# A graph and expert kernel on Trainium2: four edge columns of a block instead of two are picked on chip

## The chip, the core and the metric

The kernel runs on one core of one Trainium2 chip, as one launch. The metric is the device time of that launch in microseconds, the median of several runs; 3595.81 us for the kernel before (three runs, 3595.11 to 3597.74). Engines are named as in the profile: PE (TensorE), DVE (VectorE), ACT (ScalarE), POOL (GpSimd), SP (SyncE).

## What is computed

The reference, cut to what matters here:

```python
x = x + segment_sum((layernorm(x) @ W.T + b)[dst], src)           # graph layer: 6250 nodes, 200000 edges
z = layernorm(x)                                                  # 6250 x 256
h = z @ W_gat                                                     # 16 features: 4 heads x 4 experts
e = leaky_relu(a_src[src2] + a_dst[dst2], 0.2)                    # 131072 edges and one loop per node
alpha = softmax of e over the edges with the same dst2
agg = segment_sum(h[src2] * alpha, dst2) + b_gat                  # the router
scores = layernorm(agg).reshape(M, 4, 4).mean(1); top 2 of 4 experts, weights w by softmax
out = sum over experts e of g_e * (gelu(z @ W1[e] + b1[e]) @ W2[e] + b2[e])     # 256 -> 512 -> 256
x = x + out
```

Everything is float32. The graph layer, the sorts and the final sum are not touched by the change.

## The kernel before, in words

The program first sorts edges and does the graph layer; from about 2185 us on comes the **router and expert stage**, which is where the change lies. Two streams of work run beside each other in it.

**Experts.** The 49 tiles of 128 nodes are worked through in chunks: chunk 0 has one tile (`REST`), chunks 1 to 12 have 4 tiles (`CHT`). For each of the 4 experts e of a chunk PE does the "up" product in four parts f = 0 to 3 (L1112, into two banks in turn), ACT makes gelu of each part (L908), and PE does the "down" product for the tiles n = 0 to 3 (L1130), each closed by a product of a row of ones with the bias `b2s` (L1131, float32, one row of weights). ACT then copies the four tiles out of PSUM (L917), and SP stores them.

**Router blocks.** The sorted edges lie as 1073 columns of 128 edges, cut into 36 blocks of 30 columns (`GW`; the last has 23), three blocks to a chunk: block k belongs to chunk i and expert e with k = 3(i - 1) + e, e = 0 to 2; expert 3 has no block. A column needs, for each of its edges, the 24 numbers of a node's row in the table. POOL fetches them by one indirect DMA per column (L722, `gather_block`), into a ring of three blocks; it may refill a slot when the block three before has been stored. The last `PICKS` columns of a block are not gathered but picked on chip, during the block before:

- DVE writes a one-hot matrix of the low index digit for each of these columns (`low_hot`, L1655), PE transposes them (L1122), ACT copies them back (L912).
- PE multiplies the one-hot with the table, which lies in SBUF as 50 x 24 numbers per partition (`pick`, L1101: three products of 512, 512 and 176 columns into one PSUM area `ps_pick`).
- DVE masks the 50 rows by the high digit (L1632, `products`) and sums over the 50 (L1637), in `choose`.

There is one `ps_pick`, so each pick waits on `rows_chosen` until every choose before it is done, and each choose waits for its pick. Picks and chooses thus form one serial chain, numbered j * PICKS + m (column m for block j + 1).

What DVE does for block k, in `router_block`, in order: `low_hot` for block k + 1; choose(k - 1, m) for m = 1 and up; wait for the gathered columns; copy the picked rows in (L1663); the scores and running maxima (L1665 to L1682); choose(k, 0); wait for ACT's Exp of this block (`block_exp`); scale and scan (L1686 to L1699), after which the block is stored.

ACT's queue is in order too: its Exp for block k (L921) stands behind the copy of expert e's output (L917), which waits for the last down product of that expert. The gelu of the next expert stands behind that Exp.

Where PE does the picks is written by hand into `expert_chunk`: column 0 for block j + 1 after down tile n = 1 of expert e; column 1 after up part f = 1 of the following expert that has a block. For e = 2 the following one is expert 0 of the next chunk, since `rest` leaves expert 3 out.

Of the kernel before, what the change touches and what calls it, by code (L numbers as in the profile page):

```python
# [6 lines left out]
BF16 = mybir.dt.bfloat16  # L7
# [68 lines left out]
def gnn_ffn_kernel(nc, x, src, dst, gnn_W, gnn_b, W_gat, att_src, att_dst, b_gat, ln_gamma, ln_beta,  # L76
# [55 lines left out]
    BLOCK_WAITS = 9  # L132
    PICKS = 2
    PREPS = GG * NCH - 2
# [5 lines left out]
    with ctx:  # L140
# [9 lines left out]
        def sb(name, shape, dt=F32):  # L150
            return ctx.enter_context(nc.sbuf_tensor(name, shape, dt))
# [82 lines left out]
        onehot = mid[:, :].rearrange("p (r t c) -> p r t c", r=RING, t=WIN)  # L234
        scratch = sb("scratch", [P, 64 * HQ // 2 + P * HQ // 2 + (RAW_W[1] + 1) // 2])
        oh_hi = scratch[:, 0:64 * HQ // 2].bitcast(BF16).rearrange("p (q c) -> p q c", q=HQ)
        oh_lo = scratch[:, 64 * HQ // 2:(64 + P) * HQ // 2].bitcast(BF16).rearrange("p (q c) -> p q c", q=HQ)
        junk = scratch[:, (64 + P) * HQ // 2:].bitcast(BF16)[:, 0:RAW_W[1]]
        products = scratch[:, 0:NBP * ROW].rearrange("p (n f) -> p n f", f=ROW)
        picked_rows = scratch[:, NBP * ROW:NBP * ROW + PICKS * ROW].rearrange("p (m f) -> p m f", f=ROW)  # L240
# [68 lines left out]
        b1s = sb("b1s", [P, EXP, FC])  # L309
        b2s = sb("b2s", [1, EXP, D])  # L310
        tails_t = step_iota[0:NS, 0:4 * P].rearrange("p (a c) -> p a c", a=4)
        run_m = sb("run_m", [NS, P + 1])
# [51 lines left out]
        gat_in = [s(f"gat_in{g}") for g in range(GG)]  # L364
        low_ready, low_turned, low_copied = s("low_ready"), s("low_turned"), s("low_copied")
        rows_picked, rows_masked, rows_chosen = s("rows_picked"), s("rows_masked"), s("rows_chosen")
        xc_in, up_done, act_done, down_done, y_copied = (s("xc_in"), s("up_done"), s("act_done"),
# [130 lines left out]
        def _(sp):  # L498
# [117 lines left out]

            load_chunk(NCH * CHT, REST)
            expert_outputs(0, NCH * CHT, REST, 0, False)
            with sp.Fori(1, NCH) as i:
# [327 lines left out]
        def _(pe):  # L947
# [156 lines left out]
            def expert_chunk(i, tiles, first, picks=(), rest=()):  # L1104
                T = tiles * P
                pe.wait_ge(xc_in, 16 * i + 16)
                for e in range(EXP):
                    for f in range(FC):
                        if not (first and e == 0 and f < 2):
                            pe.wait_ge(act_done, (i * EXP + e) * FC + f - 1)  # L1110
                        for k in range(KC):
                            last = nc.tensor.matmul(bank(f % 2)[:, 0:T], w1s[:, e, k, f * P:(f + 1) * P],  # L1112
                                                    xc[:, 0:tiles, k * P:(k + 1) * P], start=(k == 0), stop=(k == KC - 1))
                        last.then_inc(up_done, 1)
                        if f == 1 and e in rest:
                            for m in range(1, PICKS):
                                pick((i - 1) * GG + e - 1, m)
                    j = (i - 1) * GG + e
# [8 lines left out]
                    for n in range(tiles):  # L1127
                        y = ps[:, 1024 + n * D:1024 + (n + 1) * D]
                        for f in range(FC):
                            nc.tensor.matmul(y, hidden[:, e % 2, f, n * P:(n + 1) * P], w2s[:, e, f, :], start=(f == 0), stop=False)  # L1130
                        last = nc.tensor.matmul(y, ones[0:1, :], b2s[0:1, e, :], start=False, stop=True)  # L1131
                        if n == tiles - 1:
                            last.then_inc(down_done, 1)
                        if n == 1 and e in picks:
                            pe.wait_ge(low_copied, j + 1)
                            pick(j, 0)

# [34 lines left out]
        def _(dve):  # L1172
# [425 lines left out]
            normalise(UNITS - 1, 0, False)  # L1598

            done(V.tensor_scalar(last_counts[:, 0:1], last_counts[:, 64:65], -1.0, None, ALU.mult))  # L1600
            done(V.tensor_tensor(counts, counts, last_counts, ALU.add))
# [271 lines left out]
```

## Time and profile before

| what | value |
|---|---|
| median of three runs | 3595.81 us |
| the profiled execution, its own time | 3594.31 us |
| its span, first to last instruction | 3592.3 us |
| mean granted PE clock | 0.873 |
| PE busy over the span | 2634.5 us (73%) |
| DVE busy | 2379.4 us (66%) |
| ACT busy | 1433.7 us (40%) |
| POOL busy | 2564.5 us (71%) |

All times of the trace are microseconds from the start of the span. The span lacks 2.0 us of the execution's time, at its ends; a time worked out from the trace is one of the profiled execution, which lies 1.5 us under the median. Busy time of POOL leaves out the issuing of its DMAs. An engine's timeline gives the start and the length of runs of instructions, and in brackets the idle time before with what ended it; with pipelined products the distance of two starts, not the length, tells what one of them takes from the engine.

### The profile page before, as it was taken

The page shows a single profiled execution, that of the slowest core. Times are in us where ns is not written, and L with a number is a line of the kernel's source. Part 1 is how long each engine was busy: PE and PEld are TensorE (multiplying, and loading weights), DVE is VectorE, ACT ScalarE, POOL GpSimd, SP SyncE. Part 2 cuts the span into 40 slices and gives each one's busy share as a digit, 9 for nine tenths or more (in the row PEclk, how much of TensorE's full clock was granted, in tenths as well). Part 3 has the DMA queues.
Part 4 walks back from the last instruction along what each step waited for, and adds up shares of the span by engine and source line. Part 5 has one row for each costly group of instructions (what it writes and reads, how often), then busy time and mean ns, then how long its engine had stood idle before and what let it go on. Part 6 is the DMA issues. An engine that isn't in the chain of part 4 may idle for free.

```text
span 3592.3 us, 51654 instructions
## 1 busy us (share of the span) xinstructions
PE 2634.5 (73%) x9057; PEld 1616.7 (45%) x9057; DVE 2379.4 (66%) x5884; ACT 1433.7 (40%) x4275; POOL 2564.5 (71%) x2692
## 2 busy tenths in 40 slices
PE   3776776777677676766766666998888888888856
PEld 2444444444444444444444444554444444444425
DVE  8767788887767777777777755565555555555546
ACT  5357666655444444444444422222222222222224
POOL 2467777777777777777777776777777777777761
PEclk8889899988887888888788886999999999999978
DMA  5134444444444444444444443221222222122246
GB/s 162 48 98 116 116 115 116 113 112 116 116 116 116 115 116 116 116 115 115 116 116 114 127 115 115 55 52 41 46 47 46 47 46 45 41 46 47 46 141 252
DMA packets 181279, 346.05 MB, mean 96 GB/s; under 512 B 48988, under 2 KB 113637, under 8 KB 181072
## 3 DMA queue, kind: packets, MB, share of 16 engines
q0 software_dynamic: 108832, 237.35, 26.5%
q1 hardware_dynamic: 70976, 105.23, 8.2%
q8 instruction: 82, 1.34, 0.2%
q14 instruction: 125, 1.02, 0.1%
q10 hardware_dynamic: 1264, 1.11, 0.1%
HBM read 283.33 MB, written 60.17 MB: 96 GB/s over the span
## 4 chain that ended last, share of the span: by engine, by line
POOL 39%; DMA 25%; issue 18%; DVE 7%; PE 5%; SPq 4%; ACT 2%; DVEq 0%; POOLq 0%; ACTq 0%
POOL big L722 26%; DMA gathered<-h_d,big 24%; POOL gathered L707 11%; SPq L555 4%; PE ps L1066 3%; POOL big L739 1%; ACT scratch L783 1%; PE ps L987 1%; DVE big L1515 1%; DVE big L1201 1%; DVE big L1202 1%; DVE big L1241 1%; DVE big L1814 1%; DVE big L1242 0%; DVE big L1231 0%
## 5 line engine op out<-in xcount | busy, mean ns | idle before, releaser
L707 POOL DMA_INDIRECT gathered<-h_d,big x1564 | 1484.0, 949 | 492.3 <-issue 276.3
L1066 PE MATMUL ps<-gathered,mid 128*128 x3512 | 1267.8, 496 | 575.3 <-SPq L552 337.6
L722 POOL DMA_INDIRECT big<-tab_d,big x1005 | 952.0, 947 | 306.3 <-issue 306.3
L1066 PEld LDWEIGHTS ps<-gathered,mid 128*128 128x128 f32 x3512 | 716.6, 226 | 945.6 <-issue 819.2
L1515 DVE TENSOR_TENSOR big<-big,ps 128x280 f32 x878 | 387.7, 442 | 368.9 <-PE ps L1066 354.8
L772 ACT ACTIVATE ps<-big 128x576 f32<-128x576 f32 (+3 forms) x342 | 222.2, 650 | 656.4 <-DVEq L1555 593.5
L1112 PE MATMUL ps<-late,weights 128*128 128x512 f32 (+1 forms) x832 | 391.4, 618 | 102.8 <-ACT gathered L908 96.0
L1492 DVE SCALAR_TENSOR_TENSOR mid<-ps,big,step_rows 128x256 f32<-128x256 f32 x878 | 415.1, 473 | 38.0 <-DVE big L1202 21.8
L1130 PE MATMUL ps<-weights,gathered 128*128 128x256 f32 x1568 | 387.3, 390 | 27.7 <-ACT gathered L908 27.7
L864 ACT ACTIVATE scratch<-digit_axis,big 128x128 bf16<-128x128 f32 x1024 | 395.5, 386 | 0.0
L863 ACT ACTIVATE scratch<-digit_axis,big 128x64 bf16<-128x64 f32 x1024 | 341.3, 333 | 32.9 <-PE ps L1072 32.8
L1130 PEld LDWEIGHTS ps<-weights,gathered 128*128 128x128 f32 x1568 | 283.5, 190 | 115.3 <-ACT gathered L908 48.7
L1501 DVE BATCH_NORM_STATS2 big<-big x580 | 247.8, 427 | 103.0 <-DVE big L1202 32.0
L1112 PEld LDWEIGHTS ps<-late,weights 128*128 128x128 f32 x832 | 161.2, 208 | 287.1 <-issue 172.1
L917 ACT ACTIVATE mid<-ps 128x1024 f32<-128x1024 f32 (+1 forms) x52 | 50.6, 974 | 568.8 <-PE ps L1131 568.8
L1201 DVE TENSOR_TENSOR big<-big,ps 128x576 f32<-128x576 f32 (+3 forms) x342 | 249.8, 730 | 12.7 <-ACT ps L772 12.0
L1202 DVE TENSOR_TENSOR big<-big,ps 128x576 f32<-128x576 f32 (+3 forms) x342 | 249.6, 730 | 0.0
L1632 DVE SCALAR_TENSOR_TENSOR scratch<-iota_c,stats,ps 128x1200 f32<-128x1200 f32 x68 | 99.3, 1460 | 216.3 <-PE ps L1101 216.3
L908 ACT ACTIVATE gathered<-ps,b1s 128x512 f32<-128x512 f32 (+1 forms) x208 | 133.8, 661 | 260.0 <-PE ps L1112 259.1
L1101 PE MATMUL ps<-late,step_iota 128*128 128x512 f32 (+1 forms) x408 | 170.0, 557 | 64.5 <-DVE scratch L1637 64.5
L1637 DVE TENSOR_REDUCE scratch<-scratch 128x24 f32<-128x1200 f32 x68 | 206.4, 3035 | 2.3
L858 ACT ACTIVATE step_rows<-big 128x2 f32 x878 | 165.5, 190 | 69.6 <-DVE mid L1492 52.4
(317 smaller groups left out, 2362.9 us busy)
## 6 DMA issues: line engine op xcount, KB each, us to landing
gathered<-h_d,big POOLq DMA_INDIRECT x1564, 2.8
y_d<-mid SPq DMA_DIRECT2D x48, 512.0 KB, 2.8
big<-tab_d,big POOLq DMA_INDIRECT x1005
sums_d<-big SPq DMA_DIRECT2D x35, 360.0 KB, 2.4
weights<-y_d SPq DMA_DIRECT2D x12, 1024.0 KB, 9.0
h_d<-gathered SPq DMA_DIRECT2D x25, 280.0 KB, 2.2
xT_d<-gathered SPq DMA_DIRECT2D x25, 256.0 KB, 2.0
big<-in_x SPq DMA_DIRECT2D x3, 2048.0 KB, 10.1
```

Of the source, the lines that this page charges most:

```text
L707: nc.gpsimd.indirect_dma_start(gathered[:, n % RING, t, :], None, h_d[:, :], bass.IndirectOffsetOnAxis(ap=tile_cols[c][:, at:at + 1], axis ...
L722: nc.gpsimd.indirect_dma_start(edge_ring[:, g, q, :], None, tab_d[:, :], bass.IndirectOffsetOnAxis(ap=gat_slot[:, g, q:q + 1], axis=0)).th ...
L863: nc.scalar.activation(oh_hi[:, q % HQ, :], digit_axis[:, 0:64], ACT.Sign, bias=dig_hi[:, q:q + 1])
L864: nc.scalar.activation(oh_lo[:, q % HQ, :], digit_axis[:, :], ACT.Sign, bias=dig_lo[:, q:q + 1]).then_inc(digit_ready, 1)
L1066: last = nc.tensor.matmul(ps_step[k % PRING], onehot[:, k % RING, t, :], flat[:, bass.ds(slot + t * DX, DX)], start=(t == 0), stop=(t == W ...
L1112: last = nc.tensor.matmul(bank(f % 2)[:, 0:T], w1s[:, e, k, f * P:(f + 1) * P], xc[:, 0:tiles, k * P:(k + 1) * P], start=(k == 0), stop=(k ...
L1130: nc.tensor.matmul(y, hidden[:, e % 2, f, n * P:(n + 1) * P], w2s[:, e, f, :], start=(f == 0), stop=False)
L1201: V.tensor_tensor(tlo, lo, hi, ALU.min)
L1202: last = V.tensor_tensor(thi, lo, hi, ALU.max)
L1492: V.scalar_tensor_tensor(out=onehot[:, k % RING, :, :], in0=ps_iota.unsqueeze(1).to_broadcast([P, WIN, P]), scalar=block_base[:, k:k + 1], ...
L1501: V.bn_stats(nodes[:, bass.ds(last_col[0] + DX, 6)], nodes[:, bass.ds(last_col[0], D)]).then_inc(stats_in, 1)
L1515: V.tensor_tensor(nodes[:, bass.ds(col, DX)], nodes[:, bass.ds(col, DX)], ps_step[k % PRING], ALU.add).then_inc(step_added, 1)
```

## The change

Four edits, in one diff:

- `PICKS` goes from 2 to 4: each block but the first and the last takes 4 columns from picks, and POOL gathers 26 instead of 28. `low_hot`, its transposes, their copy, `picked_rows` and `step_iota` grow with it.
- The picks stand at 4 places: columns 0 and 1 after down tiles n = 1 and n = 3 of expert e, columns 2 and 3 after up parts f = 1 and f = 3 of the following expert that has a block. The code of `choose` and its places on DVE stay: column 0 inside the block, columns 1 to 3 at the start of the next.
- `products` is laid out feature by feature (24 x 50), so that L1637 sums consecutive numbers; the masking L1632 now writes with a step of 50 numbers (200 bytes).
- The bias `b2` is split by DVE into three bfloat16 terms (five instructions after the normalising loop, on one partition of 1024 numbers), SP moves them to three partitions (three DMAs, waited for by PE once, before the first bias product), and the bias product takes three rows of bfloat16 instead of one of float32.

```diff
--- before.py
+++ after.py
@@ -130,7 +130,9 @@
     block_width = lambda i, g: LAST_W if i == NCH - 1 and g == GG - 1 else GW
     assert (E2 + P * MARKS) % P == 0 and 0 < LAST_W <= GW
     BLOCK_WAITS = 9
-    PICKS = 2
+    PICKS = 4
+    PICKS_DOWN = {1: 0, 3: 1}
+    PICKS_UP = {1: 2, 3: 3}
     PREPS = GG * NCH - 2
     NODE_PARTS = (0, 16, NB)
     NS = FEAT + HEADS
@@ -232,11 +234,12 @@
         hidden = flat[:, 0:2 * FC * CHT * P].rearrange("p (s f c) -> p s f c", s=2, f=FC)
         mid = sb("mid", [P, RING * WIN * P])
         onehot = mid[:, :].rearrange("p (r t c) -> p r t c", r=RING, t=WIN)
-        scratch = sb("scratch", [P, 64 * HQ // 2 + P * HQ // 2 + (RAW_W[1] + 1) // 2])
+        scratch = sb("scratch", [P, max(64 * HQ // 2 + P * HQ // 2 + (RAW_W[1] + 1) // 2, 3 * EXP * D // 2)])
         oh_hi = scratch[:, 0:64 * HQ // 2].bitcast(BF16).rearrange("p (q c) -> p q c", q=HQ)
         oh_lo = scratch[:, 64 * HQ // 2:(64 + P) * HQ // 2].bitcast(BF16).rearrange("p (q c) -> p q c", q=HQ)
         junk = scratch[:, (64 + P) * HQ // 2:].bitcast(BF16)[:, 0:RAW_W[1]]
-        products = scratch[:, 0:NBP * ROW].rearrange("p (n f) -> p n f", f=ROW)
+        b2_parts = scratch[0:1, 0:3 * EXP * D // 2].bitcast(BF16).rearrange("p (a e c) -> p a e c", a=3, e=EXP)
+        products = scratch[:, 0:NBP * ROW].rearrange("p (f n) -> p n f", n=NBP)
         picked_rows = scratch[:, NBP * ROW:NBP * ROW + PICKS * ROW].rearrange("p (m f) -> p m f", f=ROW)
         yst = mid[:, :].rearrange("p (s n c) -> p s n c", s=2, n=CHT)
         step_iota = sb("step_iota", [P, max(C_STEPS[1], 2 * PICKS * P, 4 * P)])
@@ -308,6 +311,7 @@
         w2s = weights[:, EXP * KC * HID:].rearrange("p (e k f) -> p e k f", e=EXP, k=FC)
         b1s = sb("b1s", [P, EXP, FC])
         b2s = sb("b2s", [1, EXP, D])
+        b2_terms = sb("b2_terms", [3, EXP, D], BF16)
         tails_t = step_iota[0:NS, 0:4 * P].rearrange("p (a c) -> p a c", a=4)
         run_m = sb("run_m", [NS, P + 1])
         run_s = sb("run_s", [NS, P + 1])
@@ -363,6 +367,7 @@
         slot_ready, gathers_begun = s("slot_ready"), s("gathers_begun")
         gat_in = [s(f"gat_in{g}") for g in range(GG)]
         low_ready, low_turned, low_copied = s("low_ready"), s("low_turned"), s("low_copied")
+        b2_split, b2_in = s("b2_split"), s("b2_in")
         rows_picked, rows_masked, rows_chosen = s("rows_picked"), s("rows_masked"), s("rows_chosen")
         xc_in, up_done, act_done, down_done, y_copied = (s("xc_in"), s("up_done"), s("act_done"),
                                                          s("down_done"), s("y_copied"))
@@ -615,6 +620,9 @@
 
 
             load_chunk(NCH * CHT, REST)
+            sp.wait_ge(b2_split, 1)
+            for a in range(3):
+                sp.dma_start(b2_terms[a:a + 1, :, :], b2_parts[:, a, :, :]).then_inc(b2_in, 16)
             expert_outputs(0, NCH * CHT, REST, 0, False)
             with sp.Fori(1, NCH) as i:
                 expert_outputs(i, (i - 1) * CHT, CHT, i * CHT, True)
@@ -1112,9 +1120,8 @@
                             last = nc.tensor.matmul(bank(f % 2)[:, 0:T], w1s[:, e, k, f * P:(f + 1) * P],
                                                     xc[:, 0:tiles, k * P:(k + 1) * P], start=(k == 0), stop=(k == KC - 1))
                         last.then_inc(up_done, 1)
-                        if f == 1 and e in rest:
-                            for m in range(1, PICKS):
-                                pick((i - 1) * GG + e - 1, m)
+                        if e in rest and f in PICKS_UP:
+                            pick((i - 1) * GG + e - 1, PICKS_UP[f])
                     j = (i - 1) * GG + e
                     if e in picks:
                         pe.wait_ge(low_ready, j + 1)
@@ -1128,12 +1135,14 @@
                         y = ps[:, 1024 + n * D:1024 + (n + 1) * D]
                         for f in range(FC):
                             nc.tensor.matmul(y, hidden[:, e % 2, f, n * P:(n + 1) * P], w2s[:, e, f, :], start=(f == 0), stop=False)
-                        last = nc.tensor.matmul(y, ones[0:1, :], b2s[0:1, e, :], start=False, stop=True)
+                        if first and e == 0 and n == 0:
+                            pe.wait_ge(b2_in, 3 * 16)
+                        last = nc.tensor.matmul(y, ones_bf[:, :], b2_terms[:, e, :], start=False, stop=True)
                         if n == tiles - 1:
                             last.then_inc(down_done, 1)
-                        if n == 1 and e in picks:
+                        if e in picks and n in PICKS_DOWN:
                             pe.wait_ge(low_copied, j + 1)
-                            pick(j, 0)
+                            pick(j, PICKS_DOWN[n])
 
             expert_chunk(0, REST, True)
             expert_chunk(1, CHT, False, range(GG), range(1, GG))
@@ -1596,6 +1605,12 @@
                 for par in range(2):
                     normalise(2 * i + par, par, False)
             normalise(UNITS - 1, 0, False)
+
+            dve.wait_ge(w2_in, 16 * (4 + 3 * EXP))
+            for a in range(2):
+                done(V.tensor_copy(b2_parts[:, a, :, :], b2s[:, :, :]))
+                done(V.tensor_tensor(b2s[:, :, :], b2s[:, :, :], b2_parts[:, a, :, :], ALU.subtract))
+            V.tensor_copy(b2_parts[:, 2, :, :], b2s[:, :, :]).then_inc(b2_split, 1)
 
             done(V.tensor_scalar(last_counts[:, 0:1], last_counts[:, 64:65], -1.0, None, ALU.mult))
             done(V.tensor_tensor(counts, counts, last_counts, ALU.add))
```

How the rows move. First PE, in the loop over chunks, from the last bias product of expert 0 to the pick after part f = 1 of expert 1 (L1131 is the bias product, L1112 an up part, L1101 a pick). Before:

```order
L1131 MATMUL ps<-b2s,ones 128x256
L1110 REGISTER_ALU
L1112 MATMUL ps<-late,weights 128x512 x4
L1097 REGISTER_ALU
L1101 MATMUL ps<-late,step_iota 128x512 x2
L1101 MATMUL ps<-late,step_iota 128x176
```

And now, the same stretch (L1140, L1120, L1109 are the same products):

```order
L1140 MATMUL ps<-b_terms,ones_bf 128x256
L1105 REGISTER_ALU
L1109 MATMUL ps<-late,step_iota 128x512 x2
L1109 MATMUL ps<-late,step_iota 128x176
L1118 REGISTER_ALU
L1120 MATMUL ps<-late,weights 128x512 x4
L1105 REGISTER_ALU
L1109 MATMUL ps<-late,step_iota 128x512 x2
L1109 MATMUL ps<-late,step_iota 128x176
```

A pick, with its own wait, now stands between the last down tile and the first up part; the one after part f = 1 stays.

Then PE a little further on, parts f = 2 and f = 3 of expert 1 and the transposes (L1122). Before:

```order
L1110 REGISTER_ALU
L1112 MATMUL ps<-late,weights 128x512 x2
L1110 REGISTER_ALU
L1112 MATMUL ps<-late,weights 128x512 x2
L1120 REGISTER_ALU
L1122 MATMUL ps<-ident,step_iota 128x128 x2
```

And now (L1129 are the transposes):

```order
L1118 REGISTER_ALU
L1120 MATMUL ps<-late,weights 128x512 x2
L1118 REGISTER_ALU
L1120 MATMUL ps<-late,weights 128x512 x2
L1105 REGISTER_ALU
L1109 MATMUL ps<-late,step_iota 128x512 x2
L1109 MATMUL ps<-late,step_iota 128x176
L1127 REGISTER_ALU
L1129 MATMUL ps<-ident,step_iota 128x128 x4
```

Another pick has come between part f = 3 and the transposes, which are four instead of two.

Last DVE, at the start of a block in the loop, from the last `low_hot` on (L1655; L1632 and L1637 are a choose, L1663 is the copy of the picked rows). Before:

```order
L1655 TENSOR_SCALAR step_iota<-iota_c,stats 128x128
L1630 ISA
L1632 ISA
L1632 SCALAR_TENSOR_TENSOR scratch<-iota_c,stats,ps 128x1200
L1637 TENSOR_REDUCE scratch<-scratch 128x24
L1660 ISA
L1662 REGISTER_ALU
L1663 COPY big<-scratch 128x48
```

And now (L1670; L1647 with L1652):

```order
L1670 TENSOR_SCALAR step_iota<-iota_c,stats 128x128
L1645 ISA
L1647 ISA
L1647 SCALAR_TENSOR_TENSOR scratch<-iota_c,stats,ps 128x50x24
L1652 TENSOR_REDUCE scratch<-scratch 128x24
L1645 REGISTER_ALU
L1647 ISA
L1647 SCALAR_TENSOR_TENSOR scratch<-iota_c,stats,ps 128x50x24
L1652 TENSOR_REDUCE scratch<-scratch 128x24
L1645 REGISTER_ALU
L1647 ISA
```

One choose ahead of the block's own work has become three, each with its wait for a pick: behind these rows the third one follows, and only then the copy, of 96 numbers instead of 48.

## Rows read from the trace of the kernel before

**Rows 1.** Groups by line, POOL: count, then busy us, mean ns, idle before.

```profile
L722 POOL DMA_INDIRECT big<-tab_d,big x1005 | 952.0, 947 | 306.3 <-issue 306.3
```

**Rows 2.** Timeline of PE, steady chunk: start us, length, product, idle before.

```profile
2838.57 0.69 PE L1131 MATMUL ps<-b2s,ones 1*128 1x256 f32 x2
...
2846.84 3.70 PE L1112 MATMUL ps<-late,weights 128*128 128x512 f32 x8
2850.37 2.18 PE L1101 MATMUL ps<-late,step_iota 128*128 128x512 f32 x6
2852.39 3.60 PE L1112 MATMUL ps<-late,weights 128*128 128x512 f32 x8
...
2856.76 1.99 PE L1130 MATMUL ps<-weights,gathered 128*128 128x256 f32 x8 [0.56 <-ACT gathered L908]
...
2868.97 3.70 PE L1112 MATMUL ps<-late,weights 128*128 128x512 f32 x8
...
2891.10 3.70 PE L1112 MATMUL ps<-late,weights 128*128 128x512 f32 x8
2901.27 4.37 PE L1101 MATMUL ps<-late,step_iota 128*128 128x512 f32 x6 [6.47 <-DVE scratch L1637]
2905.43 4.17 PE L1112 MATMUL ps<-late,weights 128*128 128x512 f32 x8
...
2934.67 6.69 PE L1112 MATMUL ps<-late,weights 128*128 128x512 f32 x8 [8.38 <-ACT gathered L908]
```

**Rows 3.** Timeline of PE in the graph layer: a bfloat16 bias product.

```profile
141.39 0.30 PE L988 MATMUL ps<-bias,ones_bf 3*128 3x304 bf16 x1
```

**Rows 4.** Timeline of DVE around one block of the same chunk.

```profile
2857.68 0.27 DVE L1663 COPY big<-scratch 128x48 f32<-128x48 f32 x1 [0.42 <-DMA big<-tab_d,big]
...
2861.78 0.27 DVE L1682 TENSOR_TENSOR big<-big 128x120 f32<-128x120 f32 x1
...
2871.93 0.22 DVE L1686 COPY big<-big 128x120 f32<-128x120 f32 x1 [3.09 <-ACT big L921]
...
2877.67 0.48 DVE L1655 TENSOR_SCALAR step_iota<-iota_c,stats 128x128 f32<-128x128 f32 x2
2878.11 1.47 DVE L1632 SCALAR_TENSOR_TENSOR scratch<-iota_c,stats,ps 128x1200 f32<-128x1200 f32 x1
2879.60 3.03 DVE L1637 TENSOR_REDUCE scratch<-scratch 128x24 f32<-128x1200 f32 x1
```

**Rows 5.** Timeline of ACT, from the copy of expert 0 to the block's Exp.

```profile
2869.16 1.02 ACT L917 ACTIVATE mid<-ps 128x1024 f32<-128x1024 f32 x1 [12.18 <-PE ps L1131]
...
2871.49 0.40 ACT L921 ACTIVATE big<-big 128x240 f32<-128x240 f32 x1
```

**Rows 6.** Groups by line and shape, DVE: the choose and other sums.

```profile
L1637 DVE TENSOR_REDUCE scratch<-scratch 128x24 f32<-128x1200 f32 x68 | 206.4, 3035 | 2.3
...
L1632 DVE SCALAR_TENSOR_TENSOR scratch<-iota_c,stats,ps 128x1200 f32<-128x1200 f32 x68 | 99.3, 1460 | 216.3 <-PE ps L1101 216.3
...
L1608 DVE TENSOR_REDUCE small<-flags 128x1 f32<-128x1073 f32 x1 | 1.3, 1262 | 0.0
...
L1787 DVE TENSOR_REDUCE big<-big 128x132 f32<-128x528 f32 x1 | 1.1, 1080 | 0.0
...
L1776 DVE TENSOR_REDUCE big<-big 128x33 f32<-128x528 f32 x1 | 0.7, 703 | 0.0
```

**Rows 7.** Busy time by stretch: us, busy by engine (count), PEclk, DMA share, GB/s.

```profile
2894.00:2896.00 2.00, 0.80 (x2) 0.00 (x0) 1.86 (x10) 0.00 (x0) 1.59 (x2) 1.00 0.58 164
...
2903.00:2905.00 2.00, 2.00 (x4) 0.82 (x3) 2.00 (x12) 0.00 (x0) 1.70 (x2) 0.50 0.14 12
```

**Rows 8.** Timeline of DVE, first block: its wait for gathered columns.

```profile
2226.41 0.18 DVE L1665 COPY big<-flags 128x30 int32<-128x30 int32 x1 [2.10 <-DMA big<-tab_d,big]
```

**Rows 9.** Timeline of PE: start of chunk 1, end of the last expert.

```profile
2250.16 7.13 PE L1112 MATMUL ps<-late,weights 128*128 128x512 f32 x16 [0.54 <-DMA late<-xT_d]
...
3468.39 0.69 PE L1131 MATMUL ps<-b2s,ones 1*128 1x256 f32 x2
```

## The prediction

> **What bounds the kernel now.** I read the groups by line first, then the timelines of PE, DVE and ACT through one steady chunk, then the granted clock around PE's waits. In the router and expert stage POOL is never idle except for issuing: 1005 gathers take 952.0 us and 306.3 us of issue [rows 1], so one costs (952.0 + 306.3) / 1005 = 1.252 us. A block of 28 gathers is 35.1 us, a chunk of 84 is 105.2 us. PE needs less: expert 0 of a chunk takes 2868.97 - 2846.84 = 22.13 us, and so does expert 1 (to 2891.10), each with two picks of 2852.39 - 2850.37 = 2.02 us [rows 2]. Three of these and an expert without picks (22.13 - 4.04 = 18.1) make 84.5 us. The rest of PE's chunk is waiting: 6.47 us for a choose of DVE and 8.38 us for ACT [rows 2]. Both waits hang on the gathered columns of a block, so on POOL.
>
> **What it removes.** 34 blocks gather two columns less: 68 x 1.252 = 85.1 us, and POOL's chunk becomes 78 x 1.252 = 97.7 us. If POOL still sets the pace, that is the gain. So the question is whether the other engines can do a chunk in 97.7 us.
>
> **PE's own work.** An expert with picks gets two more, +4.04 us. Its four bias products go from 0.69 us [rows 2] to about the 0.30 us of a three-row bfloat16 product of 304 columns [rows 3]: -4 x 0.39 = -1.56. The 0.56 us that PE waits for gelu before the down tiles [rows 2] is covered by the pick after f = 3, and two more transposes take part of it: I count -0.3, between 0 and -0.56. So 24.3 us, and 18.1 - 1.56 = 16.5 for expert 3: 3 x 24.3 + 16.5 = 89.4 us a chunk. By work alone PE fits.
>
> **What a choose costs now.** The sum L1637 took 3.035 us over 1200 numbers 96 bytes apart; consecutive numbers went through L1608 at 1.262 us for 1073, so 1200 take 1.41 us [rows 6]. The mask L1632 took 1.460 us and now writes with a step of 200 bytes; no row shows a DVE write of single numbers so far apart. Below: 1.46 us, nothing lost (I exclude a gain, as it handles the same 1200 numbers). Above: what the step cost the reading sum, 3.035 - 1.41 = 1.63 us, added to 1.46, 3.09 us. Between them, L1787 reads with a small step and takes 1.080 us for 528 numbers where L1776 takes 0.703 us on consecutive ones [rows 6]; 0.71 ns a number, so 0.86 us for 1200. I take this one, 2.32 us: L1787 is the mildest step among these rows, a write may be buffered where a read may not, and the value lies midway between ends that no row decides. A choose is then 3.73 us (between 2.87 and 4.50) against 4.50 before.
>
> The Trainium skill, page "SBUF — State Buffer", section "Specifications (TRN2)", says that SBUF lines are 16 bytes and that each cross to a new line pays a penalty unless a line is hit at least twice; every number of the new L1632 goes to a new line. The rows on the reading side agree with it, no row here shows the writing side; by that rule at the full price of the reading sum the choose would stay at 4.50 us and the time would be that of rival B.
>
> **The chain that takes POOL's place.** Let D be the end of an expert's last down tile, say 2868.97. ACT copies the output (2869.16), runs the Exp of the block (2871.49) [rows 5], and DVE goes on with the block at 2871.93, which is D + 2.96 [rows 4]. Its second half lasts to 2877.67, 5.74 us; then `low_hot`, 0.44 us for two columns [rows 4], 0.88 for four. Only then comes choose(k, 1), here at 2878.11, and with 3.73 us it ends at D + 13.3. Before the change PE asked for nothing behind that choose until the next block's first pick, after f = 2 and 3, transposes and two down tiles. Now the pick after f = 1 of the next expert wants the result. PE gets there at D + 2.02 (pick 1) + 3.53 (f = 0 and 1, 2850.37 - 2846.84 [rows 2]) + 0.9 (below) = D + 6.45. It waits 6.85 us, and nothing on PE can pass the waiting pick: the rest of the up product, gelu, the transposes and the down tiles are all queued behind it. This happens after experts 0 and 1. After expert 2 it doesn't, since expert 3 (16.5 us) lies between. Two waits: 13.7 us a chunk.
>
> Two smaller waits come with a choose of 3.73 us. The pick after f = 3 follows pick 2 by 3.53 us of up product, its choose takes 3.73 and some 0.3 of handing over: 0.5 us. The pick after n = 3 needs choose 0, which comes after choose 3 (4.0), the block's first half (2857.68 to 2862.05, 4.4 [rows 4]) and its own 3.7: 12.1 us after pick 3. PE takes 24.3 - 3 x 2.02 - 2 x 3.53 = 11.2 us for that stretch: 0.9 us. Three blocks: 4.2 us.
>
> Then the clock. At the wait of 6.47 us PE's granted clock was down at 0.50, that is 1.2 instead of 2.4 GHz [rows 7], while PE worked on: the pick behind it took 4.37 instead of 2.18 us, the two up parts 4.17 instead of 3.60 [rows 2]. That is 2.76 us; it cost nothing as long as POOL was behind. A wait of 6.85 us should do the same, twice a chunk: 5.5 us.
>
> The chunk is then 89.4 + 13.7 + 4.2 + 5.5 = 112.8 us against 105.2. POOL's 97.7 us is covered with room, so POOL now waits for its ring slots.
>
> **The sum.** Chunk 1 begins at 2250.16 [rows 9], now 1.56 us sooner for the bias products of chunk 0. Eleven chunks of 112.8 are 1240.8, less 4.0, as expert 0 of chunk 1 has no picks in its up product. In the last chunk expert 0 takes 24.3, expert 1 has two picks and one long wait (20.6 + 6.85 + 2.76), experts 2 and 3 take 16.5 each: 87.5. PE ends at 2248.6 + 1240.8 - 4.0 + 87.5 = 3572.9 instead of 3469.0 (3468.39 and one bias product [rows 9]): +103.9 us. DVE's last blocks hang on the same chain, so the gathers of the node sums and the loads of expert outputs, with which the final stage starts, both move by about this much. 3594.3 + 104 = 3698 us for the profiled execution; the median lay 1.5 us higher: **3699 us**.
>
> The bias split I cost at nothing. Five DVE instructions of 1024 numbers are under 5 x 1.26 = 6.3 us [rows 6]; DVE has 2.10 us of waiting there [rows 8], and the block it delays is the first of a ring of three. If PE has to wait for the terms, it is some us, once.
>
> **Rivals.**
> A. The step of the write is free: choose 2.87 us. The small waits vanish, the long ones stay (chosen at D + 12.4, PE there at D + 5.55, 6.9 us): 89.4 + 13.8 + 5.5 = 108.7, PE's end 3528, +59: 3655 us. For it: rows show only reads that pay.
> B. The write pays what the sum paid: choose 4.50. The wait after n = 3 is 2.45, after f = 3 1.3, after f = 1 6.1 us: 89.4 + 12.2 + 11.3 + 5.5 = 118.4, +168 with its waits in the last chunk: 3763 us. For it: the sum's price came from nearly the same step.
> C. As A, but the clock is not lowered behind these waits: 103.2 us a chunk, PE's end 3464, -5: 3591 us, no change. Against it: the 0.50 of rows 7 behind a wait shorter than these.
> D. POOL still bounds, and the kernel is faster. The place is the pick after f = 1: if wait and lowered clock come to less than (97.7 - 89.4) / 2 = 4.1 us there instead of 9.6, POOL gives back its 85.1 us, and PE, at 97.7 a chunk, ends some 65 us sooner: 3510 to 3530 us. It needs the second half of a block or ACT's way to Exp to be some 5 us shorter than rows 4 and 5 show. Only an error in my reading of who waits for whom would do that.
>
> **Chances.** Forecast 0.38, A 0.28, B 0.23, C 0.05, D 0.06. The range takes in A and B with a few us at either end, for the clock's cost (the up parts behind the wait of 8.38 us took 6.69 instead of 3.60 [rows 2]) and the transposes: 3640 to 3770 us; the forecast's own is 3670 to 3730. A measurement of this kernel tells some 0.2%, 7 us, from no change. Faster than that 0.06 (D), within it 0.05 (C), slower 0.89.
>
> **What would show it.** Right: L722 no longer in one row without idle time, but waiting for stored blocks; PE's pick after f = 1 of experts 1 and 2 idle for 6 to 7 us on DVE's sum, and the clock at 0.50 behind it; L1637's successor at 1.4 us; L1632's successor near 2.3 us (near 1.5 is A, near 3.1 is B); bias products near 0.3 us. Wrong: POOL gathering without a gap through the stage, or PE's waits at that pick under 4 us.

## The result, and the profile after

The changed kernel takes 3693.13 us (median of four runs, 3689.67 to 3694.72), the kernel before on the same chip 3595.46: 1.027 times as long, with a 95% interval of 1.0252 to 1.0288. The forecast was 3699 us. The profiled execution took 3689.67 us, its span 3687.7: 95.4 us more than before.

The groups by line, POOL:

```profile
L730 POOL DMA_INDIRECT big<-tab_d,big x937 | 888.0, 948 | 421.2 <-issue 335.0 <-DMA sums_d<-big 86.2
L747 POOL DMA_INDIRECT big<-sums_d,end_idx x49 | 47.1, 962 | 77.1 <-DMA sums_d<-big 62.4 <-issue 14.6
```

The 68 gathers are gone, and POOL now waits 86.2 us for stored blocks, where [rows 1] had nothing but issue. It no longer sets the pace. The page of the profile follows the work that ended last back to the start of the run (its section 4). By line, with shares of the span, this chain was led by the gathers of the router stage (L722) before:

```profile
POOL big L722 26%; DMA gathered<-h_d,big 24%; POOL gathered L707 11%; SPq L555 4%; PE ps L1066 3%; POOL big L739 1%; ACT scratch L783 1%; PE ps L987 1%; DVE big L1515 1%; DVE big L1201 1%; DVE big L1202 1%; DVE big L1241 1%; DVE big L1814 1%; DVE big L1242 0%; DVE big L1231 0%
```

Now, by engine and by line, no gather of the router stage (L730) is among its lines of 1% or more; PE's picks (L1109) and DVE's choose (L1647, L1652) stand in it:

```profile
DMA 28%; PE 24%; DVE 17%; POOL 13%; issue 10%; SPq 5%; ACT 3%; DVEq 0%; ACTq 0%; POOLq 0%
DMA gathered<-h_d,big 26%; POOL gathered L715 12%; PE ps L1137 7%; PE ps L1109 7%; PE ps L1120 5%; DVE scratch L1647 5%; SPq L560 4%; DVE scratch L1652 3%; DVE big L1712 3%; PE ps L1074 2%; POOL big L747 1%; PE ps L995 1%; ACT scratch L791 1%; ACT L929 1%; PE ps L1140 1%
```

The timeline of PE through one chunk, from one long wait to the same one a chunk later (start, length, product, idle before; L1109 is a pick, L1120 an up part, L1137 a down tile, L1140 a bias product, L1129 the transposes):

```profile
2836.64 4.37 PE L1109 MATMUL ps<-late,step_iota 128*128 128x512 f32 x6 [6.36 <-DVE scratch L1652]
2840.81 4.59 PE L1120 MATMUL ps<-late,weights 128*128 128x512 f32 x8
...
2847.25 0.60 PE L1129 MATMUL ps<-ident,step_iota 128*128 128x128 f32 x4
...
2849.51 0.28 PE L1140 MATMUL ps<-b_terms,ones_bf 3*128 3x256 bf16 x1
2849.72 1.99 PE L1137 MATMUL ps<-weights,gathered 128*128 128x256 f32 x8
...
2859.56 2.28 PE L1109 MATMUL ps<-late,step_iota 128*128 128x512 f32 x6 [1.36 <-DVE scratch L1652]
...
2871.43 4.37 PE L1109 MATMUL ps<-late,step_iota 128*128 128x512 f32 x6 [6.15 <-DVE scratch L1652]
...
2881.94 0.60 PE L1129 MATMUL ps<-ident,step_iota 128*128 128x128 f32 x4
...
2894.37 2.28 PE L1109 MATMUL ps<-late,step_iota 128*128 128x512 f32 x6 [1.47 <-DVE scratch L1652]
...
2916.37 2.18 PE L1109 MATMUL ps<-late,step_iota 128*128 128x512 f32 x6
...
2922.60 2.28 PE L1109 MATMUL ps<-late,step_iota 128*128 128x512 f32 x6 [0.62 <-DVE scratch L1652]
2924.72 0.60 PE L1129 MATMUL ps<-ident,step_iota 128*128 128x128 f32 x4
2925.16 1.89 PE L1137 MATMUL ps<-weights,gathered 128*128 128x256 f32 x8
...
2935.40 0.28 PE L1140 MATMUL ps<-b_terms,ones_bf 3*128 3x256 bf16 x1
2936.87 2.28 PE L1109 MATMUL ps<-late,step_iota 128*128 128x512 f32 x6 [1.19 <-DVE scratch L1652]
2938.99 3.60 PE L1120 MATMUL ps<-late,weights 128*128 128x512 f32 x8
2948.92 3.81 PE L1109 MATMUL ps<-late,step_iota 128*128 128x512 f32 x6 [6.33 <-DVE scratch L1652]
```

Two waits of over 6 us for DVE's sum, at the pick after f = 1 of experts 1 and 2, and none after f = 1 of expert 0 (2916.37, behind expert 3). The pick behind a long wait lasts 3.8 to 4.4 us here instead of 2.2. The chunk takes 2948.92 - 2836.64 = 112.3 us.

What those waits are for stands in the timelines of DVE and, below, of ACT, after the last bias product at 2935.40:

```profile
2938.57 0.22 DVE L1701 COPY big<-big 128x120 f32<-128x120 f32 x1 [1.75 <-ACT big L929]
...
2944.26 0.88 DVE L1670 TENSOR_SCALAR step_iota<-iota_c,stats 128x128 f32<-128x128 f32 x4
2945.05 2.38 DVE L1647 SCALAR_TENSOR_TENSOR scratch<-iota_c,stats,ps 128x1200 f32<-128x1200 f32 x1
2947.46 1.40 DVE L1652 TENSOR_REDUCE scratch<-scratch 128x24 f32<-128x1200 f32 x1
```

```profile
2935.80 1.02 ACT L925 ACTIVATE mid<-ps 128x1024 f32<-128x1024 f32 x1 [9.84 <-PE ps L1140]
2936.84 1.28 ACT L929 ACT_TABLE_LOAD   x1
2938.13 0.40 ACT L929 ACTIVATE big<-big 128x240 f32<-128x240 f32 x1
```

The last down tile gives PE free at D = 2935.40 + 0.21 = 2935.61 (a bias product takes 2849.72 - 2849.51 = 0.21 us). ACT copies, runs the Exp, DVE goes on at D + 2.96, has its second half, `low_hot`, the choose, and PE's pick starts at D + 13.3. Of the 2.96 us, 1.28 are a table load of ACT (2936.84) between the copy and the Exp, so it lies on this chain as well. The groups of DVE by shape, for the choose of [rows 6]:

```profile
L1647 DVE SCALAR_TENSOR_TENSOR scratch<-iota_c,stats,ps 128x1200 f32<-128x1200 f32 x136 | 324.7, 2388 | 350.4 <-PE ps L1109 350.4
...
L1652 DVE TENSOR_REDUCE scratch<-scratch 128x24 f32<-128x1200 f32 x136 | 190.8, 1403 | 4.7
```

The mask went from 1.460 to 2.388 us, the sum from 3.035 to 1.403; a choose is 3.79 us. Last, busy time by stretch for PE's clock (columns as in [rows 7]) ahead of and behind the wait that ends at 2948.92:

```profile
2938.00:2942.00 4.00, 4.00 (x12) 1.84 (x11) 3.39 (x18) 2.50 (x4) 0.00 (x0) 1.00 0.36 129
...
2949.00:2951.00 2.00, 2.00 (x3) 0.97 (x4) 0.00 (x0) 0.00 (x0) 1.70 (x2) 0.50 0.14 12
...
2953.00:2956.00 3.00, 3.00 (x8) 1.13 (x6) 2.97 (x2) 0.69 (x1) 2.39 (x3) 1.00 0.10 11
```

The granted clock is 1.00 (2.4 GHz) in the stretch in which PE works ahead of the wait, 0.50 (1.2 GHz) when PE comes out of the wait, and 1.00 again from 2953 on, after PE has been at work.

### The profile page after: what moved, and what is told of

Read it like the earlier page. It is cut to its first block, busy times and chain, and to the rows that moved or that the text cites. A ratio compares the mean times of both kernels' runs of the same rounds, so it can differ in the third digit from the quotient of the medians.

```text
span 3687.7 us, 52650 instructions
## 1 busy us (share of the span) xinstructions
PE 2697.6 (73%) x9337; PEld 1658.2 (45%) x9337; DVE 2603.5 (71%) x6093; ACT 1449.0 (39%) x4275; POOL 2500.7 (68%) x2624
## 3 DMA queue, kind: packets, MB, share of 16 engines
q8 instruction: 83, 1.36, 0.2%
## 4 chain that ended last, share of the span: by engine, by line
DMA 28%; PE 24%; DVE 17%; POOL 13%; issue 10%; SPq 5%; ACT 3%; DVEq 0%; ACTq 0%; POOLq 0%
DMA gathered<-h_d,big 26%; POOL gathered L715 12%; PE ps L1137 7%; PE ps L1109 7%; PE ps L1120 5%; DVE scratch L1647 5%; SPq L560 4%; DVE scratch L1652 3%; DVE big L1712 3%; PE ps L1074 2%; POOL big L747 1%; PE ps L995 1%; ACT scratch L791 1%; ACT L929 1%; PE ps L1140 1%
## 5 line engine op out<-in xcount | busy, mean ns | idle before, releaser
L730 POOL DMA_INDIRECT big<-tab_d,big x937 | 888.0, 948 | 421.2 <-issue 335.0
L1647 DVE SCALAR_TENSOR_TENSOR scratch<-iota_c,stats,ps 128x1200 f32<-128x1200 f32 x136 | 324.7, 2388 | 350.4 <-PE ps L1109 350.4
L1109 PE MATMUL ps<-late,step_iota 128*128 128x512 f32 (+1 forms) x816 | 354.5, 576 | 200.1 <-DVE scratch L1652 199.6
L1137 PE MATMUL ps<-weights,gathered 128*128 128x256 f32 x1568 | 384.3, 388 | 12.3 <-ACT gathered L916 12.3
L1120 PE MATMUL ps<-late,weights 128*128 128x512 f32 (+1 forms) x832 | 365.5, 586 | 9.3 <-DMA late<-xT_d 6.9
L1109 PEld LDWEIGHTS ps<-late,step_iota 128*128 128x128 f32 x816 | 162.4, 212 | 416.3 <-DVE scratch L1652 248.3
L1137 PEld LDWEIGHTS ps<-weights,gathered 128*128 128x128 f32 x1568 | 283.7, 190 | 67.9 <-ACT gathered L916 24.2
L1210 DVE TENSOR_TENSOR big<-big,ps 128x576 f32<-128x576 f32 (+3 forms) x342 | 249.3, 729 | 12.4 <-ACT ps L780 11.5
L1120 PEld LDWEIGHTS ps<-late,weights 128*128 128x128 f32 x832 | 158.2, 201 | 163.0 <-issue 149.0
L1652 DVE TENSOR_REDUCE scratch<-scratch 128x24 f32<-128x1200 f32 x136 | 190.8, 1403 | 4.7
```

The source lines that it names most:

```text
L730: nc.gpsimd.indirect_dma_start(edge_ring[:, g, q, :], None, tab_d[:, :], bass.IndirectOffsetOnAxis(ap=gat_slot[:, g, q:q + 1], axis=0)).th ...
L1109: last = nc.tensor.matmul(ps_pick[:, a:b], low_hot_t[:, m, :], flat_table[:, a:b], start=True, stop=True)
L1647: V.scalar_tensor_tensor(out=products, in0=iota_c[:, 0:NBP].unsqueeze(2).to_broadcast([P, NBP, ROW]), scalar=high_of[:, bass.ds((j + 1) * ...
L1652: V.tensor_reduce(picked_rows[:, m, :], products.rearrange("p n f -> p f n"), axis=AX.X, op=ALU.add).then_inc(rows_chosen, 1)
```

## The experiments

The theory: in the stage PE, ACT and DVE form the chain of the prediction, and it alone sets 112 us a chunk. Its rival: POOL, or the plain number of picks, still sets the time. Ratios are to the kernel before on the same chip.

**Is the gathering worth anything?** (e3) POOL fetches 28 columns of a block again; the picks still overwrite four. The first of the four lines that change (the others are the same count in the later gathers and in DVE's wait for them):

```diff
-gather_block(0, g, GW - PICKS if g else GW, True)
+gather_block(0, g, GW - 2 if g else GW, True)
```

> The changed kernel with POOL gathering 28 columns again (two of them overwritten by picked rows): 68 gathers more, 85 us of POOL. If the chain of picks sets the pace at 111 us a chunk, POOL's 105.2 us still fits: 3693 us, at most 10 more. Rival, POOL still sets the pace somewhere: up to 85 us more, 3778 us.

3696.42 us, ratio 1.0269 (1.0252 to 1.0286), the same as the change. So 68 gathers, 85 us of POOL, are worth nothing here, and rival D has no ground. POOL still waits 32.5 us for stored blocks in it.

**Undo one part: the layout of the products (e1), the bias terms (e4).**

```diff
-products = scratch[:, 0:NBP * ROW].rearrange("p (f n) -> p n f", n=NBP)
+products = scratch[:, 0:NBP * ROW].rearrange("p (n f) -> p n f", f=ROW)
```

> Four picks, but products again row by row (mask writes consecutively, sum reads 96 bytes apart): a choose of about 4.50 us instead of the 3.79 us of the changed kernel. Chain of picks and chooses sets the pace: each block's first half and choose 0 start later, +4.8 us a chunk, some 3750 us (3735 to 3770). Rival, PE's work sets the pace and DVE is covered: 3693 us, within 8.

3777.23 us, ratio 1.0488 (1.047 to 1.0505), somewhat over the range. This kernel is rival B's case, a choose of 4.50 us, and its PE timeline shows what B left out:

```profile
2849.45 2.18 PE L1109 MATMUL ps<-late,step_iota 128*128 128x512 f32 x6
...
2883.70 4.37 PE L1109 MATMUL ps<-late,step_iota 128*128 128x512 f32 x6 [5.96 <-DVE scratch L1652]
2892.81 2.28 PE L1109 MATMUL ps<-late,step_iota 128*128 128x512 f32 x6 [1.25 <-DVE scratch L1652]
...
2908.55 3.95 PE L1109 MATMUL ps<-late,step_iota 128*128 128x512 f32 x6 [2.37 <-DVE scratch L1652]
...
2968.71 2.18 PE L1109 MATMUL ps<-late,step_iota 128*128 128x512 f32 x6
```

The waits are near those of B (6.1, 1.3, 2.45), but the pick behind the wait of 2.37 us runs slow as well (granted clock 0.50 from 2908.6 to 2910.6), as do some others at this place. Ahead of a long wait that is taken up, as the wait behind this pick is 4.19 and not 5.96 us; ahead of expert 3, where no long wait follows, it isn't (3.35 us at 2945.01). The pick after n = 1 waits 0.23 us, too. The chunk is 2968.71 - 2849.45 = 119.3 us against B's 118.4.

The bias with one row of float32; DVE also leaves out the subtraction of the split, so that `b2s` stays whole:

```diff
-last = nc.tensor.matmul(y, ones_bf[:, :], b2_terms[:, e, :], start=False, stop=True)
+last = nc.tensor.matmul(y, ones[0:1, :], b2s[0:1, e, :], start=False, stop=True)
```

> The changed kernel with the float32 bias product of one row again. Each down tile is 0.41 us longer, all four of an expert stand between two long waits: +1.6 us an expert, some +5.4 us a chunk, 3757 us (3740 to 3775). Rival, PE's work is hidden behind the waits: 3693 us, within 8.

3766.26 us, ratio 1.0458 (1.0441 to 1.0476). In PE's timeline the pick after n = 3 starts at D without a wait, and the long wait is longer:

```profile
2902.76 2.28 PE L1109 MATMUL ps<-late,step_iota 128*128 128x512 f32 x6
...
2916.10 4.37 PE L1109 MATMUL ps<-late,step_iota 128*128 128x512 f32 x6 [7.62 <-DVE scratch L1651]
```

The long pick starts 2916.10 - 2902.76 = 13.3 us after D here as well, so the longer bias products cost their time ahead of D. With the chain in charge the terms are worth (1.0458 - 1.027) x 3595 = 68 us, and the layout (1.0488 - 1.027) x 3595 = 78 us. So the change holds two edits that shorten its chain, and one, the two more picks, that makes the chain the bound.

**Where in the chain.** First (e5) the choose of column 1 goes ahead of DVE's wait for Exp:

```diff
 if prepares:
-    choose(k, 0)
+    for m in range(2):
+        choose(k, m)
 dve.wait_ge(block_exp, k + 1)
```

> The changed kernel, but DVE does choose(k, 1) before it waits for the block's Exp instead of at the start of the next block. If that choose standing behind the block's second half is the cause, the wait of 6.2 us at the pick after f = 1 falls under 1 us, and a smaller one of some 4.8 us comes up at the pick after f = 3, since choose 2 now stands behind the second half: 1.2 to 3.4 us saved per long wait, 3645 us (3618 to 3668). Rival, the wait comes from PE or ACT and not from DVE's order: 3693 us, within 8, with the wait where it was.

3651.75 us, ratio 1.0158 (1.0141 to 1.0175). The wait after f = 1 is down to 0.6 us and another has come, two up parts further on, since choose 2 still stands behind the second half of the block:

```profile
2859.76 4.37 PE L1109 MATMUL ps<-late,step_iota 128*128 128x512 f32 x6 [4.56 <-DVE scratch L1652]
```

**What the clock costs.** (e6) PE multiplies through the long wait; the six products are read by nobody (the profile counts each float32 product as two, so it shows x12).

```diff
+if f == 1 and e:
+    for _ in range(6):
+        nc.tensor.matmul(bank(7), w1s[:, e, 0, 0:P], xc[:, 0:tiles, 0:P], start=True, stop=True)
 pick((i - 1) * GG + e - 1, PICKS_UP[f])
```

> The changed kernel with six more products (up weights by the chunk's input, into a PSUM bank that nobody reads then; results unused) before the pick after f = 1 of experts 1 and 2, 5.3 us of PE inside the wait of 6.2 us. If the lowered clock costs 2.2 us behind each of the 23 long waits, the picks there take 2.2 instead of 4.4 us and the time falls to 3643 us (3635 to 3660). Rival, the clock costs nothing on the chain: 3693 us or a little more.

3650.81 us, ratio 1.0153 (1.0136 to 1.017). DVE's chain is as long as before, and PE still waits for its end; only PE's work behind the wait is faster, by 42 us for 23 waits, 1.8 us each. The granted clock stays at 1.00 through the products and the pick (2927 to 2932 and 2933.5 to 2935.5). In the timeline of PE, the added products (L1126) and the pick:

```profile
2927.23 5.31 PE L1126 MATMUL ps<-late,weights 128*128 128x512 f32 x12
2933.46 2.28 PE L1109 MATMUL ps<-late,step_iota 128*128 128x512 f32 x6 [0.92 <-DVE scratch L1655]
```

Then both (e11), e5_choose_early with five such products in front of the pick after f = 3, where its wait is:

> e5_choose_early (choose of column 1 ahead of DVE's wait for Exp) with five products whose result is not used (4.4 us) in front of the pick behind f=3 of experts 1 and 2, in the wait that e5_choose_early has left there. Theory: that wait stays as time, and the pick behind it runs at the full clock: 23 x 2.2 = 50 us off 3652 us, 3602 us (3590 to 3615). Rival, that the clock costs nothing there or the products run over the wait's end: 3645 us or more.

3609.05 us, ratio 1.0034 (1.0024 to 1.0043). The two gains add (41 + 42 us off 3693 is 3610), and four picks are nearly back at the time before.

**Picks at other places.** (e8) Four picks after n = 0, n = 2, f = 1 and f = 3, two chooses early:

```diff
-PICKS_DOWN = {1: 0, 3: 1}
+PICKS_DOWN = {0: 0, 2: 1}
```

> Four picks as in the changed kernel, but the first two after n = 0 and n = 2, and two chooses before the wait for Exp. The pick after f = 1 no longer waits, the pick after f = 3 does, some 4.3 us, and the pick after n = 2 some 2 us: 108 us a chunk, 112 if the clock falls behind the wait of 4.3 us: 3665 us (3645 to 3695), still slower than before the change since one serial chain of four picks and chooses does not fit. Rival, only the places were wrong: POOL sets the pace at 97.7 us, 3520 us or less.

3705.12 us, ratio 1.0306 (1.0289 to 1.0324): a miss of 40 us. The timeline of PE, with the picks after f = 3, n = 0 and n = 2:

```profile
2852.05 3.96 PE L1109 MATMUL ps<-late,step_iota 128*128 128x512 f32 x6 [4.17 <-DVE scratch L1652]
...
2860.04 2.28 PE L1109 MATMUL ps<-late,step_iota 128*128 128x512 f32 x6 [1.66 <-DVE scratch L1652]
...
2867.99 2.28 PE L1109 MATMUL ps<-late,step_iota 128*128 128x512 f32 x6 [1.60 <-DVE scratch L1652]
```

I had priced the waits after f = 3 (4.3 us) and n = 2 (2 us), and they came at 4.2 and 1.6. Not priced was the wait after n = 0: between pick 3 and that pick PE has the transposes and one down tile, some 2.5 us, for a choose of 3.8. It is 1.2 to 1.7 us, three times a chunk. And the clock fell behind the wait after f = 3 (3.96 instead of 2.2 us), which the expectation had only as its worse case. A chunk takes some 112.6 us instead of 108.

**Three picks.** Columns after n = 0, n = 2 and f = 1, two chooses early (e7), and in the change's own manner, after n = 1, f = 1 and f = 3 with one choose early (e9). The places of e7:

```diff
-PICKS = 4
-PICKS_DOWN = {1: 0, 3: 1}
-PICKS_UP = {1: 2, 3: 3}
+PICKS = 3
+PICKS_DOWN = {0: 0, 2: 1}
+PICKS_UP = {1: 2}
```

> Three picks, after down tiles n = 0 and n = 2 and after up part f = 1, with chooses 0 and 1 before the wait for the block's Exp; bias terms and consecutive sums stay. The chain then has no pick that waits for a choose behind the second half, PE has some 84 us a chunk, and POOL with 27 columns a block sets the pace at 101.4 us: 34 gathers less than before the change, 42.6 us: 3553 us (3545 to 3565). Rival, the chain of picks sets the pace with three as well: over 3595 us.

3558.91 us, ratio 0.9901 (0.9885 to 0.9918): 1% faster than the kernel before, where four picks were slower.

> Three columns of a block picked on chip, at the places in the manner of the change: column 0 behind n=1 of the same expert, columns 1 and 2 behind f=1 and f=3 of the next expert; one choose ahead of DVE's wait for Exp, as in the change. Chain theory: the pick behind f=3 waits some 4.3 us (as in e5_choose_early) and the work behind it loses some 2.2 us to the lowered clock, so PE needs some 83.4 + 2 x 6.5 = 96 to 97 us for a chunk, under the 101.4 us that POOL needs for its 81 gathers: POOL sets the time, as in e7_three_picks, and it is 3559 us (3551 to 3567). Rival, that the places decide with three picks too: over 3575 us.

3560.71 us, ratio 0.9897 (0.9881 to 0.9914). PE does wait there, 4.33 us, with the granted clock at 0.50 behind it (2897.6 to 2899.6), and it costs nothing, as POOL's 81 gathers of a chunk (101.4 us) take longer. The place of a pick decides only where the chain is the bound.

Then e7 with the old layout and the float32 bias (e10), that is three picks without the gain of the other two edits (what is left of the split, three copies and three DMAs, runs unused):

> e7_three_picks with the float32 bias product and with the products written row by row, so that the sum reads numbers 96 bytes apart, both as in the kernel before. Theory: PE needs some 90 us for a chunk and a few us of small waits, still under POOL's 101.4 us: the same time as e7_three_picks, about 3559 us (3550 to 3580). Rival, that the bias terms and the consecutive numbers carry the gain of e7_three_picks: toward 3595 us or more.

3557.54 us, ratio 0.9888 (0.9872 to 0.9905). The groups by line, POOL:

```profile
L730 POOL DMA_INDIRECT big<-tab_d,big x971 | 924.6, 952 | 295.9 <-issue 295.0 <-DMA sums_d<-big 0.6 <-DVE big L1679 0.3
```

POOL gathers with next to no gap but issue. 34 gathers less at 1.252 us are 42.6 us; gathers and issuing fell by 37.8 us (from 952.0 + 306.3 to 924.6 + 295.9), since a gather takes 952 instead of 947 ns on the mean, and the three kernels with three picks are 36 to 40 us faster than the kernel before.

**The two helping edits with POOL as the bound.** (e2) The change with two picks, at the places of before:

> Two picks at the old places, 28 gathers, but bias terms and consecutive sums of the change. POOL-bound again: a chunk of 105.2 us and the time of the kernel before, 3595 us, within 8; both edits hidden. Rival, one of the two edits costs or gains by itself: outside 3587 to 3603, towards 3620 or more if the bias split or its three DMAs delay the start.

3615.57 us, ratio 1.0038 (1.0024 to 1.0052). The expectation missed: it is slower than before. The last run (e12) takes back the layout, so that the bias terms alone are left:

> e2_two_picks with the products written row by row as in the kernel before, so that the bias terms are the only edit left of the change. e2_two_picks was 0.4% slower than the kernel before, with POOL bounding and its gathers at a mean of 961 instead of 947 ns. If the layout of the products is what lengthens the gathers, this runs at the time of the kernel before (ratio 0.998 to 1.002) with a mean of 947 to 953 ns; if the bias terms do it, the ratio stays at 1.003 to 1.005 and the mean near 961 ns. Either way POOL waits only for issue, so no change in PE's or DVE's own work can show.

3596.5 us, ratio 1.0002 (0.9992 to 1.0011). POOL's gathers in the groups by line, first of e2, then of this one:

```profile
L730 POOL DMA_INDIRECT big<-tab_d,big x1005 | 965.5, 961 | 306.4 <-issue 306.1 <-DVE big L1680 0.3
```

```profile
L730 POOL DMA_INDIRECT big<-tab_d,big x1005 | 954.8, 950 | 306.3 <-issue 306.3
```

POOL waits for next to nothing but issue in either, but its gathers are 11 ns longer on the mean with the new layout. They are not all a little longer: of the 1005 gathers 24 took over 1.2 us in e2 and 4 in e12, and the 24 hold some 10 of the 13.5 us by which e2's gathers are longer than those of the kernel before. They stand at one moment: 21 of the 24 began 0.6 to 0.7 us after DVE's L1704 (the first products of a block's second half), as here in e2:

```profile
2846.18 0.85 DVE L1704 TENSOR_TENSOR big<-big 128x120 f32<-128x120 f32 x4
...
2846.82 1.36 POOL L730 DMA_INDIRECT big<-tab_d,big  x1 [0.30 <-issue]
```

The strided write is not needed for it. In e10, which has the old layout, all five gathers of over 1.2 us began 0.6 to 0.7 us after L1704 as well:

```profile
2871.66 0.86 DVE L1704 TENSOR_TENSOR big<-big 128x120 f32<-128x120 f32 x4
...
2872.24 1.42 POOL L730 DMA_INDIRECT big<-tab_d,big  x1 [0.30 <-issue]
```

And e7, with the new layout, has a mean of 953. So what counts is when a block's second half meets a gather; the layout makes a choose shorter and so moves that work, in e2 to where it met a gather in 21 blocks. That is argued from these traces; no run moves this work and nothing else. Not every gather that began there is long, and what holds those that are stays open.

## Why the prediction came out as it did

**POOL no longer bounds; PE's work of 89.4 us a chunk fits.** Shown, by e3. Of the 112.3 us of the chunk above, 12.5 are long waits (13.7 said), 4.0 waits after n = 3 and 1.9 waits after f = 3 (0.62 for each expert, the later two taken up by the slow products, see the clock; 4.2 said for both places), 4.4 the clock (5.5 said): 89.5 is left as work.

**The chain D + 13.3.** Held in each link: Exp at D + 2.5, second half at D + 2.96 for 5.69 us (5.74), pick at D + 13.3.

**The long wait, 6.85 us, twice a chunk.** 6.1 to 6.4 measured (the first of the run is 7.7, the last 5.5). The mis-sized term lies ahead of it: the **wait after n = 3 is 1.2 to 1.5 us instead of 0.9**. From the end of pick 3 to that place PE was said to take 11.2 us; it takes 2936.87 - 1.19 - 2924.72 = 10.96. Most of the difference is gelu: the first down tile waits for it no longer. Before, the transposes began here, and the down tile behind that wait at 2856.76 [rows 2]:

```profile
2855.82 0.38 PE L1122 MATMUL ps<-ident,step_iota 128*128 128x128 f32 x2
```

Transposes and wait took 2856.76 - 2855.82 = 0.94 us; now they take 2925.16 - 2924.72 = 0.44, so 0.5 is saved where 0.3 was counted. The bias products add 0.1: from start to start one went from 0.63 to 0.21 us, 0.42 less, where the prediction took two lengths, 0.69 and 0.30, and so 0.39. Choose 0 ends when it was said to or a little later (the pick starts 12.15 to 12.4 us after pick 3 ends, said 12.1). After experts 0 and 1 the wait after n = 3 lies beside the chain from D, so what it gains the long wait loses: 0.9 + 6.85 = 7.75 said, 1.19 + 6.33 = 7.52 measured.

**The clock, 2.76 us a long wait.** The loss was sized about right, its overlap was missed. From the pick at 2836.64 to the transposes at 2847.25 are 10.61 us, behind the other wait (2871.43 to 2881.94) 10.51; at full clock the same stretch takes 2924.72 - 2916.37 = 8.35, with 0.62 us of waiting for DVE in it, so 7.73 without. The slow products lose 2.9 and 2.8 us, but the wait after f = 3 vanishes in them, and the sum had counted both: 2.2 us are left. Where the clock came back sooner, as behind 2948.92, it is less; e6 gives 1.8 on the mean.

**The mask's write step, 2.32 us.** 2.388 measured, between A's 1.46 and B's 3.09, so both rivals' price is refuted. That 2.32 came so near was luck in part: it was a reading price of another instruction, taken because it lay midway, and no row showed such a write. The Trainium skill, page "SBUF — State Buffer", section "Specifications (TRN2)", says that each cross to a new 16-byte line pays a penalty unless a line is hit at least twice. The trace agrees that a write pays, too, but not the price of the reading sum: the write step adds 2.388 - 1.460 = 0.93 us to 1200 numbers, the read step 3.035 - 1.403 = 1.63. C falls with the clock of 0.50.

**The sum.** PE was said to end 103.9 us later, at 3572.9. The last bias product is here, in PE's timeline, together with the first product of chunk 1:

```profile
2245.75 7.13 PE L1120 MATMUL ps<-late,weights 128*128 128x512 f32 x16 [0.92 <-DMA late<-xT_d]
...
3562.07 0.28 PE L1140 MATMUL ps<-b_terms,ones_bf 3*128 3x256 bf16 x1
```

It ends at 3562.3, 93 us later than before and 10.6 less than said. Of these, 2.9 us are that chunk 1 starts at 2245.75 and not 2248.6, since chunk 0 began 3.6 us sooner than before (2223.14 and 2226.77) and took 0.8 us less, where 1.56 was said; the other 7.7 are chunks of some 112.1 instead of 112.8 us and the last one. That a chunk came out within 0.7 us is luck in part: long waits and clock were 2.3 us too dear, the small waits 1.7 too cheap. The final stage followed: POOL's node sums began 96.6 us later (3555.42 and 3458.78), the span is 95.4 longer, the median 97.7. The bias split took 4.7 us of DVE, within the 6.3 allowed.

## What to carry over

Work that is moved off a bounding engine helps only as long as the chain that takes it up fits into the time that engine still needs: here one column more was worth 1% (e9) and two columns cost 2.7%, with the code otherwise the same. Ask of every wait that the moved work brings which result it needs, what stands ahead of that result on its engine's queue, and what is queued behind the wait; distances between two picks count as much as busy time. An edit that speeds up the chain (bias terms, layout) is worth 68 and 78 us where the chain bounds and nothing, or a little less than nothing, where it doesn't.

## What the runs showed of the hardware

- On DVE, 1200 float32 numbers written 200 bytes apart cost 0.93 us more than consecutive ones (0.77 ns a number), read 96 bytes apart 1.63 us more (1.36 ns).
- The lowered clock was not only behind the long waits: in e1_old_layout a pick behind 2.37 us of waiting took 3.95 instead of 2.28 us, at a granted clock of 0.50. Products that nobody reads, run in the long wait, kept the pick at 2.28 us and made the kernel 42 us faster.
- ACT's table load of 1.28 us stands between the copy of an expert's output and each block's Exp, on the chain that DVE and then PE wait for.
- Some single POOL gathers that began 0.6 to 0.7 us after DVE's L1704 took 1.3 to 1.4 instead of 0.94 us, 21 of them in e2_two_picks and five in e10_three_old, with no semaphore wait to show for it.
